# POOL's gate rows among the weight loads, and the latent steps ahead of the row maxima in a token loop

## What was changed

In the first stage the order of POOL's gate rows becomes 8 and 9 (the biases), then 0 to 7. Rows 8, 9, 0 and 1 are worked between the issues of weight pieces 11 to 15, and rows 2 to 7 among the pieces 16 to 31; the readers of the gate rows wait for `gd_step` 70, the last step. Between the stages ACT and DVE copy two banks of RVO each, where ACT copied four; a one-row Exp of ACT stands before its copies; the products of RVO and gr_w move from DVE to POOL into buffers of their own, and their sums go behind the fourth row maximum of round 0. In the loop the latent maximum and subtraction go ahead of the first row maximum on DVE, the latent exponential goes ahead of the first exponentials on ACT, the first key copy goes ahead of the second row maximum, and the second q copy goes ahead of the copy of lpT. The latent query is evacuated first of its bank and has its own semaphore; PE waits for the rest of that bank only before the key chunk. PE's transposes of lpb stand behind the second q chunk.

```diff
@@ -209,6 +209,9 @@
...
     assert CX0 + 7680 + 392 <= MX0 and MX0 + 2048 <= OB0
+    gprod = [AT("gprod%d" % i, [128, NH, HD], F32, XB1 + 4096 * i)
+             for i in range(2)]
+    assert XB1 + 8192 <= MX0
 
@@ -286,6 +289,8 @@
...
 
+    GATE_ROWS = [8, 9, 0, 1, 2, 3, 4, 5, 6, 7]
+
     def x_src(j):
@@ -362,6 +367,13 @@
...
         last = None
+        if q:
+            e.scalar_tensor_tensor(
+                out=rq_fm[:, :, :],
+                in0=bank[:, 0:256].rearrange("p (a n) -> p a n", a=2),
+                scalar=0.125, in1=rqb[:, :].unsqueeze(2).broadcast_to(
+                    [128, 2, 128]), op0=Alu.mult, op1=Alu.add
+                ).then_inc(rqf_evac, 1)
         if j is not None:
@@ -375,12 +387,6 @@
...
                                    in1=rbg[:, :], op=Alu.add)
-        if q:
-            last = e.scalar_tensor_tensor(
-                out=rq_fm[:, :, :],
-                in0=bank[:, 0:256].rearrange("p (a n) -> p a n", a=2),
-                scalar=0.125, in1=rqb[:, :].unsqueeze(2).broadcast_to(
-                    [128, 2, 128]), op0=Alu.mult, op1=Alu.add)
         last.then_inc(rq_evac, 1)
@@ -490,7 +496,7 @@
...
                 v_copy(e, pb[3], 1, 1)
-                e.wait_ge(gd_step, 63)
+                e.wait_ge(gd_step, 70)
                 e.wait_ge(zero_ready, 1)
@@ -651,7 +657,7 @@
...
                 e.wait_ge(k_evac, 3)
-                e.wait_ge(gd_step, 56)
+                e.wait_ge(gd_step, 70)
                 vgate_chunk(e, pb[0], 0).then_inc(rq_mm, 1)
@@ -689,17 +695,9 @@
...
 
-        for p in range(16):
-            x_landed(p)
-            w_piece(p)
-        e.wait_ge(const_in, 16 * 10)
-        e.wait_ge(wv_in, 16 * 8)
-        n = 0
-        for r in range(10):
+        def gate_row(r):
+            n = 7 * GATE_ROWS.index(r)
             if r < 8:
-                x_landed(16 + r)
-                w_piece(16 + 2 * r)
-                w_piece(17 + 2 * r)
                 row, dst = Wqkv[:, r, 2048:3072], Wvg[:, r, :]
@@ -718,6 +716,24 @@
...
                 n += 1
+
+        for p in range(16):
+            x_landed(p)
+            w_piece(p)
+            if p == 11:
+                e.wait_ge(const_in, 16 * 10)
+                gate_row(8)
+            elif p == 13:
+                gate_row(9)
+            elif p >= 14:
+                e.wait_ge(wv_in, 16 * 8)
+                gate_row(p - 14)
+        for r in range(8):
+            x_landed(16 + r)
+            w_piece(16 + 2 * r)
+            w_piece(17 + 2 * r)
+            if r < 6:
+                gate_row(r + 2)
         e.wait_ge(wk_in, 16 * 8)
@@ -746,6 +762,8 @@
...
     rvo_step = sem("rvo_step")
+    rvo_half = sem("rvo_half")
+    rvo_sum = sem("rvo_sum")
     k_mm = sem("k_mm")
@@ -754,6 +772,7 @@
...
     rq_evac = sem("rq_evac")
+    rqf_evac = sem("rqf_evac")
     s_mm = sem("s_mm")
@@ -964,8 +983,9 @@
...
                     e.wait_ge(rvo_ready, 1)
+                    e.wait_ge(rvo_half, 1)
                 scores(t, 0)
-                e.wait_ge(rq_evac, t + 2)
+                e.wait_ge(rqf_evac, t + 1)
                 e.wait_ge(v_evac, 2 * t + 4)
@@ -977,6 +997,7 @@
...
             if nxt:
+                e.wait_ge(rq_evac, t + 2)
                 qk_chunk(e, pb[7], 1024, 0, t + 2).then_inc(k_mm, 1)
@@ -1022,17 +1043,18 @@
...
                 values(t, 1)
-                e.wait_ge(lnorm, t + 1)
-                bank = pb[4].bitcast(BF16)
-                e.transpose(bank[:, 0:128], lpb[:, 0:128], identb[:, :])
-                e.transpose(bank[:, 128:256], lpb[:, 128:256],
-                            identb[:, :]).then_inc(lt_mm, 1)
             if nxt:
...
                 qk_chunk(e, pb[6], 0, 1, t + 2).then_inc(q_mm, 1)
+            if now:
+                e.wait_ge(lnorm, t + 1)
+                bank = pb[4].bitcast(BF16)
+                e.transpose(bank[:, 0:128], lpb[:, 0:128], identb[:, :])
+                e.transpose(bank[:, 128:256], lpb[:, 128:256],
+                            identb[:, :]).then_inc(lt_mm, 1)
             if prev:
@@ -1149,22 +1171,20 @@
...
         inst.then_inc(rkz_ready, 1)
-        e.wait_ge(rvo_ready, 1)
-        for pair in range(2):
+        e.wait_ge(rvo_mm, 1)
+        for b in range(2, 4):
+            inst = e.tensor_copy(RVO[:, 1, 512 * (b % 2):512 * (b % 2) + 512],
+                                 pb[b][:, :])
+        inst.then_inc(rvo_half, 1)
+
+        def rvo_gate(pair):
+            e.wait_ge(rvo_step, pair + 1)
             if pair:
-                e.wait_ge(rvo_step, 3)
-            e.tensor_tensor(
-                out=AVs[:, :, 0:64],
-                in0=RVO[:, pair, :].rearrange("p (h d) -> p h d", h=NH),
-                in1=glgr[:, 1, :].unsqueeze(1).broadcast_to([128, NH, HD]),
-                op=Alu.mult).then_inc(rvo_step, 1)
-            e.wait_ge(rvo_step, 3 * pair + 1)
-            e.tensor_reduce(
-                out=zt[:, :],
-                in_=AVs[:, :, 0:64],
-                axis=AX.X, op=Alu.add).then_inc(rvo_step, 1)
-            e.wait_ge(rvo_step, 3 * pair + 2)
-            e.tensor_copy(RVOg[:, pair, :], zt[:, :]).then_inc(rvo_step, 1)
+                e.wait_ge(rvo_sum, 2)
+            e.tensor_reduce(out=zt[:, :], in_=gprod[pair][:, :, :],
+                            axis=AX.X, op=Alu.add).then_inc(rvo_sum, 1)
+            e.wait_ge(rvo_sum, 2 * pair + 1)
+            e.tensor_copy(RVOg[:, pair, :], zt[:, :]).then_inc(rvo_sum, 1)
 
@@ -1237,6 +1257,15 @@
...
             if now:
+                e.wait_ge(ls_mm, t + 1)
+                lsc = pb[6][:, 0:256].rearrange("p (h l) -> p h l", h=4)
+                e.tensor_reduce(out=lm[:, :], in_=lsc, axis=AX.X,
+                                op=Alu.max).then_inc(lmx_done, 1)
+                e.wait_ge(lmx_done, t + 1)
+                e.tensor_tensor(out=lsf[:, :, :], in0=lsc,
+                                in1=lm[:, :].unsqueeze(2).broadcast_to(
+                                    [128, 4, 64]),
+                                op=Alu.subtract).then_inc(lsub, 1)
                 row_max(t, 0)
@@ -1263,19 +1292,10 @@
...
                 clips(t - 1, 6, 8)
-            if now:
-                e.wait_ge(ls_mm, t + 1)
-                lsc = pb[6][:, 0:256].rearrange("p (h l) -> p h l", h=4)
-                e.tensor_reduce(out=lm[:, :], in_=lsc, axis=AX.X,
-                                op=Alu.max).then_inc(lmx_done, 1)
-                e.wait_ge(lmx_done, t + 1)
-                e.tensor_tensor(out=lsf[:, :, :], in0=lsc,
-                                in1=lm[:, :].unsqueeze(2).broadcast_to(
-                                    [128, 4, 64]),
-                                op=Alu.subtract).then_inc(lsub, 1)
-                row_max(t, 1)
             if nxt:
                 k_copy(e, pb[7], 0, t + 2)
+            if now:
+                row_max(t, 1)
             if now:
@@ -1304,14 +1324,18 @@
...
                 row_max(t, 3)
+                if t == 0:
+                    rvo_gate(0)
+                    rvo_gate(1)
+            if nxt:
+                q_copy(e, pb[6], 1, t + 1)
+            if now:
                 e.wait_ge(lt_mm, t + 1)
...
                               ).then_inc(lt_evac, 1)
-            if nxt:
-                q_copy(e, pb[6], 1, t + 1)
             if prev:
@@ -1384,10 +1408,10 @@
...
 
+        e.activation(out=et[:, 0:2], in_=bins[:, :], func=AFT.Exp)
         e.wait_ge(rvo_mm, 1)
-        for b in range(4):
-            inst = e.copy(RVO[:, b // 2, 512 * (b % 2):512 * (b % 2) + 512],
-                          pb[b][:, :])
+        for b in range(2):
+            inst = e.copy(RVO[:, 0, 512 * b:512 * b + 512], pb[b][:, :])
         inst.then_inc(rvo_ready, 1)
@@ -1397,10 +1421,10 @@
...
             if now:
-                exps(t, 0)
                 e.wait_ge(lsub, t + 1)
...
                              func=AFT.Exp).then_inc(lexp, 1)
+                exps(t, 0)
                 exps(t, 1)
@@ -1429,6 +1453,13 @@
...
             "(c p) n -> p c n", p=128)).then_inc(wout_in, 16)
+        for pair in range(2):
+            e.wait_ge((rvo_ready, rvo_half)[pair], 1)
+            e.tensor_tensor(
+                out=gprod[pair][:, :, :],
+                in0=RVO[:, pair, :].rearrange("p (h d) -> p h d", h=NH),
+                in1=glgr[:, 1, :].unsqueeze(1).broadcast_to([128, NH, HD]),
+                op=Alu.mult).then_inc(rvo_step, 1)
         for k in range(NT):
```

## What the kernel has to compute

```python
xn = _layernorm(x, axis=-1)
x = x + attn(xn, ...) + ffn(xn, ...)

# attn, with 16 heads of 64
q, k, v = split(xn @ qkv_w + qkv_b)
local = window_attention(q, k, v)            # each token sees the 128 before it
pooled = xn.reshape(B, 64, S // 64, D).mean(axis=2)
rq = xn @ rq_w + rq_b                        # 4 latent heads of 64
rk, rv = split(pooled @ rkv_w + rkv_b)
lattn = softmax(where(lat_allowed, rq @ rk.T / 8, NEG))
remote = (lattn @ rv) @ rout_w + rout_b
gate = sigmoid(local @ gl_w + remote @ gr_w) # one number for each token and head
mixed = gate * local + (1.0 - gate) * remote
return mixed @ out_w + out_b

# ffn: BitLinear gate, up and down, inner size 4096
return bitlinear(silu(bitlinear(xn, w_gate)) * bitlinear(xn, w_up), w_down)
```

## The kernel as it stood

| what | value |
|---|---|
| time, median of 3 runs | 1262.18 us (1255.06, 1262.18, 1299.19) |
| time of the profiled execution | 1255.77 us |
| span of the profile, core 1 (slowest) | 1253.9 us |
| spans of the 8 cores | 1242.3 to 1253.9 us |
| mean granted clock of the cores | 0.948 to 0.957 |
| PE busy, 0 to 150 us | 72.8 us |
| PE busy, 180 to 540 us (token loop) | 310.5 us |
| PE busy, 540 to 1254 us | 682.8 us |
| DVE busy, 180 to 540 us | 275.3 us |
| ACT busy, 180 to 540 us | 244.6 us |
| DMA share, 0 to 120 us, by 30 us | 0.92, 1.03, 1.04, 1.04 |

### Profiler output for the unedited kernel

How to read it: one execution, slowest core, us unless ns; L and a number is a source line. 1 busy time by engine, 2 the same in 40 slices (tenths; PEclk the granted TensorE clock), 3 DMA queues, 4 the chain that set the end, 5 groups by cost and what they waited for, 6 DMA issues and landing times.

```text
span 1253.9 us, 23415 instructions; the slowest of 8 cores (1242.3 to 1253.9 us)
## 1 busy us (share of the span) xinstructions
PE 1086.5 (87%) x8196; PEld 602.3 (48%) x8196; DVE 692.8 (55%) x1365; ACT 589.8 (47%) x961; POOL 193.0 (15%) x191
## 2 busy tenths in 40 slices
PE   2457478987988899847999999999999999999997
PEld 1234267665756676623444444444444444444443
DVE  6787477777888678664677533432333333433321
ACT  3895257776777677466887621222123212321300
POOL 1178502112211211120000000000000000000021
PEclk9678689999999899968999999999999999999999
DMA  9999498786878786456995432122212230221063
GB/s 220 268 260 238 85 225 259 232 257 191 252 206 243 217 263 189 167 174 230 269 286 181 89 76 55 46 51 76 59 43 51 76 60 34 68 67 42 27 144 108
DMA packets 122866, 190.85 MB, mean 152 GB/s; under 512 B 74496, under 2 KB 76800, under 8 KB 122752
## 3 DMA queue, kind: packets, MB, share of 16 engines
q1 hardware_dynamic: 108912, 157.90, 45.5%
q0 software_dynamic: 11536, 27.27, 9.1%
q10 hardware_dynamic: 2304, 4.20, 0.9%
HBM read 162.07 MB, written 20.97 MB: 146 GB/s over the span
## 4 chain that ended last, share of the span: by engine, by line
PE 70%; DVE 8%; DMA 7%; issue 5%; POOL 5%; ACT 2%; POOLq 1%; SPq 1%; DVEq 0%; ACTq 0%
PE psum L1688 15%; PE psum L1690 15%; PE psum L1705 9%; PE psum L1702 9%; PE psum L303 7%; PE psum L1044 5%; PE psum L311 4%; DMA xb<-x_own 3%; POOL wtmp L717 3%; DMA slab<-wg_l 2%; POOL wtmp L708 2%; PE psum L926 1%; DMA slab<-wu_l 1%; PE psum L326 1%; ACT slab L1556 1%
## 5 line engine op out<-in xcount | busy, mean ns | idle before, releaser
L1688 PE MATMUL psum<-WG,XQ 128*128 128x512 fp8e4 x1024 | 389.0, 380 | 8.8 <-DVE H L1621 8.5
L1690 PE MATMUL psum<-WU,XQ 128*128 128x512 fp8e4 x1024 | 388.9, 380 | 0.0
L1621 DVE SCALAR_TENSOR_TENSOR H<-psum,usc,sg_sb 128x512 f32<-128x512 f32 x128 | 95.9, 750 | 305.9 <-ACT sg_sb L1564 305.7
L1564 ACT ACTIVATE sg_sb<-psum,gsc 128x512 f32<-128x512 f32 x128 | 87.3, 682 | 369.1 <-PE psum L1688 369.0
L1702 PE MATMUL psum<-WD,xh 128*128 128x512 fp8e4 x512 | 194.0, 379 | 0.0
L1705 PE MATMUL psum<-WD,xh 128*128 128x512 fp8e4 x512 | 194.0, 379 | 0.0
L1688 PEld LDWEIGHTS psum<-WG,XQ 128*128 128x128 bf16 x1024 | 100.3, 98 | 133.2 <-issue 14.0
L303 PE MATMUL psum<-XN,Wqkv 128*128 128x128 bf16 x2112 | 136.2, 225 | 29.1 <-DVE lsf L1272 21.3
L1690 PEld LDWEIGHTS psum<-WU,XQ 128*128 128x128 bf16 x1024 | 100.3, 98 | 120.3 <-issue 0.8
L303 PEld LDWEIGHTS psum<-XN,Wqkv 128*128 128x128 bf16 x2112 | 126.9, 101 | 33.2 <-issue 33.2
L1626 DVE TENSOR_REDUCE hmax<-H 128x1 f32<-128x512 f32 x128 | 87.7, 685 | 13.6 <-DVE H L1621 0.5
(11 more groups left out here) (196 smaller groups left out, 1409.5 us busy)
## 6 DMA issues: line engine op xcount, KB each, us to landing
slabA<-wd_l SPq DMA_DIRECT2D x36, 512.0 KB, 8.6
slab<-wu_l SPq DMA_DIRECT2D x28, 512.0 KB, 5.7
slab<-wg_l SPq DMA_DIRECT2D x24, 512.0 KB, 6.8
slabA<-wu_l SPq DMA_DIRECT2D x23, 512.0 KB, 8.4
slabA<-wg_l SPq DMA_DIRECT2D x21, 512.0 KB, 8.4
slabB<-wd_l SPq DMA_DIRECT2D x19, 512.0 KB, 9.0
xb<-x_own SPq DMA_DIRECT2D x16, 512.0 KB, 17.5
xb<-x_other SPq DMA_DIRECT2D x16, 512.0 KB, 21.8
```

What stands on the lines that cost most here:

```text
L1564: e.activation(out=sg_sb[:, i % 2, :], in_=pb[i % 2][:, :], func=AFT.Silu, scale=gsc[:, t:t + 1]).then_inc(silu_ready, 1)
L1621: e.scalar_tensor_tensor(out=hp, in0=pb[2 + i % 2][:, :], scalar=usc[:, t:t + 1], in1=sg_sb[:, i % 2, :], op0=Alu.mult, op1=Alu.mult).then ...
L1688: gi = e.matmul(bg[:, :], XQ[:, t % 4, kk, :], WG[:, nt, kk, :], start=(kk == 0), stop=(kk == 7))
L1690: ui = e.matmul(bu[:, :], XQ[:, t % 4, kk, :], WU[:, nt, kk, :], start=(kk == 0), stop=(kk == 7))
```

## Timing with the edit

Faster: a run takes 1.2% less time than it did.

The changed kernel takes 1246.66 us (median of 6 runs), the kernel before 1259.12 us (6 runs on the same chips). The ratio of the two is 0.9877, with a 95% interval of 0.9828 to 0.9927: faster by 1.2%, clear of noise. The ratio is of fast runs alone: each set of six holds one slow run, of 1284.77 and of 1299.19 us, and the ratio of the two medians with them is 0.990, inside the interval. The profiled execution took 1245.64 us, and that of the kernel before 1255.77 us.

A forecast was written before the change was run, and what follows sets the result against it. The change acts on the first 43% of the span; the last 700 us, with TensorE always busy, stay untouched. Gains 5 + 5 + 16 = 26 us off about 1258 us; predicted 1234 us, range 1219 to 1253 us.

The forecast's parts named there:

- POOL done near 125 us, and 5 us off the stage: Layer norm stage: POOL, filling its waits for x tiles with gate rows, finishes near 125 us; the norm ends the stage, saving 5 us.
- Small DVE steps would be stretched less: Layer norm stage: perhaps 6 us saved instead of 5, because small DVE steps were stretched while POOL ran.
- 5 us out of the way into the loop and round 0: Between stages: gate products on POOL, later sums and RVO copies on two engines save 4 to 6 us, counted as 5.
- the removed wait of 2.97 us: Before the change, PE's second key chunk got its bank only at 165.42 us, after waiting 2.97 us.
- 16 us in the loop, half of 32.8 us of waits: Token loop: PE's waits of 32.8 us together are moved out of its way; half, 16 us, is counted as gain.
- the half: Token loop: first and second row maximum, and exponentials the transposes need, come about 0.8 us later, so half is counted.
- the three waits: Token loop: PE waits 18.3 us for the latent maximum's subtraction, 8.2 for the latent query, 6.3 for the latent weights.
- The way to the other side: Later row maxima cost PE its gain in each of 15 rounds, a lower clock eats the start's 10 us: 1262 us.
- The part of it that had the clock fall: A lower granted clock eats the 10 us gained at the start.

## Afterwards

### Why the prediction was right in direction and too large in size

Forecast were 1234 us in a range of 1219 to 1253 us, with three gains of 5, 5 and 16 us. Off 1258 us these give 1232 us and not 1234 us; nothing in the prediction accounts for the 2 us. The time was 1246.66 us, against 1259.12 us before. The direction was right and the wide range held the time, but only about half of the gain came: of the three terms one came out, one came to nothing and one to less than half.

The main cause of the measured gain is that two waits at which the chain of work hung were taken away. POOL's gate rows no longer end the layer norm stage: its last row ends at 126.5 us and not at 143.1 us, and the next stage starts 5.0 us sooner. And in the token loop PE no longer waits 1.2 to 1.8 us a round for the subtraction of the latent maximum nor 0.5 us for the latent weights: rounds 1 to 14 take 336.1 us and not 342.9 us. With the norm stage alone put back as it was, the kernel took 1251.69 us, a ratio of 0.9929 to the kernel before, beside 0.9877 with all of the change, and its rounds stayed short. That splits the gain into about 0.5% and 0.7%, though the intervals of the two ratios overlap; the 5 us at the start of the next stage are read from the timelines.

- **POOL done near 125 us, and 5 us off the stage: right, though by two errors that cancel, so in part by luck.** POOL was done at 126.5 us. The last pooling matmul, forecast to stay at 138.5 us, came at 140.8 us. Against that, a stage that POOL ends starts the next one 3.0 us after POOL's last row, and a stage that PE ends does so after 0.3 us, which the forecast had not counted.
- **Small DVE steps would be stretched less: wrong on six of eight cores.** Summing what each DVE step of the first stage took above the shortest of its kind, core 0 had 14.0 us before and 20.5 us after. Two of POOL's rows were moved from the end of the stage to 48 to 63 us, where DVE was building the norm in a chain of small steps. From the landing of the third group's last x tile to the end of its norm DVE took 6.0 to 6.2 us before, and 10.0 to 10.4 us after on the six cores (6.8 us on the two others). With the two bias rows put back at the end (and the latent query weights loaded sooner) this was 6.0 to 6.1 us on all cores, and the last pooling matmul ended at 136.0 to 138.0 us. Which cores are hit differs from trace to trace: in three other kernels with this order of the rows it was four, five and eight of them.
- **A load that came late: not in the prediction.** POOL issues the load of the latent query weights behind the rows that moved forward, 12 us later than before, and on the two cores where the norm was not late PE waited 5.6 us for it. With that load put first the time was 1246.92 us, no better: on four cores the last of the other weights then ended the stage, and on the other four the late norm did.
- **5 us out of the way into the loop and round 0: failed.** The setup got 0.8 us shorter and round 0 got 0.9 us longer. The step that failed was to take the removed wait of 2.97 us, and the DVE work moved away, as gained. PE's waits in round 0 on core 1 added up to 5.1 us before and to 5.8 us after. The sums of the remote gate, 2.8 us of DVE, were moved behind the fourth row maximum, but ahead of the copy of the latent weights, and PE stood 5.2 us before the transposes behind that copy. In round 0 there is no output product to cover it. With the sums behind the copy, that wait fell to 2.31 us and round 0 took 22.9 us instead of 26.5 us. So 3.6 us of the missing 5 us lay in this one place.
- **16 us in the loop, half of 32.8 us of waits: the mis-sized term.** It was 6.8 us, of which 3.9 us show in rounds without stalls. The mechanism behind the half was named rightly, and its size too: the row maxima, and with them the exponentials that the transposes need, came 0.8 to 1.0 us later (round 6, core 1). But nothing in it led from these 0.8 us to a half. One of the three waits, that for the latent query, was not moved out of the way: it went from 7.6 to 4.9 us. And DVE is busy without a break from the latent maximum to the second row maximum, so what was put first pushed the rest back. In round 2 the two removed waits had taken 1.9 us; PE now waits 0.43 and 0.69 us for exponentials there, which gives back 1.1 us, and the round got 0.5 us shorter. From the fifth round on PE waits 0.55 us more for the attention values AVs, which ACT copies behind two pieces of weight work that start 0.8 us later, and rounds 6 and 11 to 13 kept their 23.7 us. With one predicated copy left out of that stretch, 0.8 us of DVE work, the 0.69 us vanished, undisturbed late rounds fell from 23.7 to 22.9 us, and the kernel took 1238.85 us, against 1260.08 us for the kernel before on that chip. So it was DVE's work in this stretch that held the rounds, and not the loads of the feed-forward weights beside them.
- **The way to the other side,** new waits of PE as long as the old ones, is what happened in rounds 6, 9 and 11 to 13; it did not in rounds 1 to 4. The part of it that had the clock fall did not come: the mean granted clock of the cores was 0.954 to 0.960 after and 0.948 to 0.957 before.

### What to carry to other kernels

A wait that is moved away is worth only the distance to the next one. Before adding up waits, follow the engine that released them: if it works without a break, putting one product first delays the others, and the gain is what the last consumer keeps. A total of waits is no sum of gains, and half of it isn't one either; the distance to the next wait can be read from the rows of one round. Work moved to an earlier idle stretch of POOL isn't free either: it stretches DVE's small steps beside it (0.17 to 2.89 us here), and it delays every DMA that POOL issues behind it.

### What the runs showed of the hardware

- Steps of DVE on 4 or 16 numbers a partition, 0.16 to 0.17 us alone, can last until POOL's elementwise operation beside them is over: 2.89 us in the norm, and 1.87 us for a step of the gate in round 9 of the kernel that left one predicated copy out. The statistics stay at 0.68 us and the reductions at 1.15 us.
- When POOL is the last engine of a stage, the next starts 3.0 us after its last sum (143.1 to 146.1 us before, 139.0 to 142.0 us with the bias rows last); with PE last it is 0.3 us. The chain of work that ended last has 2.71 us of the 3 us before on POOL's queue, on all eight cores, at the drain with which POOL ends the stage; no run left it out.
- In all kernels round 10 is slower than round 11, by 0.6 to 3.5 us on the median core, and so are some of rounds 5, 7 and 8, with PE idle for nothing that the profile shows. The changed kernel on core 0:

```profile
398.45 2.81 PE L308 MATMUL psum<-XN,Wqkv 128*128 128x128 bf16 x26 [2.70 <-issue]
```

  These stalls differ from core to core and run to run, and change the sum of the rounds by several us, as much as the parts of this change. Their cause stays open.
